# Linear layer fused by batch with the preparation of the second attention, bias as three bf16 rows, queries split from latents

## The edit

`lora_linear` and `second_prepare` become one stage, `lora_and_second_prepare`, in which each batch has statistics of its own. The bias of the linear layer is cut into three bf16 rows at the start of the kernel; a product of them with ones opens the accumulation, in place of additions on GpSimd. In the split the query products contract the latents `x @ W_q` (64 rows, kept twice, on partitions 0 to 63 and 64 to 127), which a "latent" unit makes for each half; ScalarE makes all three casts of every unit. In the last stage the first products (`spread`, `project`) of all batches are issued ahead of the second transposes (`turn`). Cut to its core:

```diff
@@ start of the kernel
-            lora_b = lb("lora_b", [P, D])
+            lora_b = lb("lora_b", [1, BANK])
+            lora_b_row = lb("lora_b_row", [1, 3, BANK], BF16)
...
-                    sp.dma_start(lora_b[:], t["lora_b"].to_broadcast([P, D])).then_inc(lora_loaded, 16)
+                    sp.dma_start(lora_b[:], t["lora_b"]).then_inc(lora_b_in, 16)
+                    sp.wait_ge(lora_b_cut, 5)
+                    sp.dma_start(lora_b_dram, lora_b_row[:].rearrange("p r n -> p (r n)")).then_inc(lora_b_out, 16)
+                    sp.wait_ge(lora_b_out, 16)
+                    sp.dma_start(lora_b_parts[:], lora_b_dram.rearrange("p (r n) -> (p r) n", r=3)).then_inc(lora_b_out, 16)
...
+                @block.gpsimd
+                def _(pool):
+                    pool.wait_ge(lora_b_in, 16)
+                    nc.gpsimd.tensor_copy(lora_b_row[:, 0, :], lora_b[:]).then_inc(lora_b_cut, 1)
+                    pool.wait_ge(lora_b_cut, 1)
+                    nc.gpsimd.tensor_tensor(lora_b_rest[:], lora_b[:], lora_b_row[:, 0, :], ALU.subtract).then_inc(lora_b_cut, 1)
...
@@ cut_units
+            def latent(n):
+                return units[n][1]["kind"] == "latent"
...
                         if n < NU:
                             b, job, half = units[n]
                             if n >= WHOLES:
-                                wait_part2(pe, n - WHOLES)
+                                if latent(n - WHOLES):
+                                    pe.wait_ge(latents_copied, halves(n - WHOLES + 1))
+                                else:
+                                    pe.wait_ge(part2_done, cuts(n - WHOLES + 1))
+                            if job["of_latents"]:
+                                pe.wait_ge(latents_copied, halves(n))
                             if rope(n):
                                 wait(pe, partner_done, ropes(n) - TURNS + 1)
-                                nc.tensor.matmul(partner(n), job["w_partner"], job["x"](b, half), start=True, stop=True)
+                                nc.tensor.matmul(partner(n), job["w_partner"], job["x_partner"](b, half), start=True,
+                                                 stop=True)
...
                 def _(dve):
-                        m = n - SECOND_LAG - 1
-                        if m >= 0 and not rope(m):
-                            dve.wait_ge(part1_off, m + 1)
-                            nc.vector.tensor_copy(part(m, 2), whole(m)).then_inc(part2_content, 1)
...
                 def _(act):
                     for n in range(NU + 2):
-                        if n < NU:
-                            wait(act, parts_out[n % DEPTH], sent(n) * 16)
+                        if n < NU and latent(n):
+                            b, job, half = units[n]
+                            act.wait_ge(projected, n + 1)
...
+                            nc.scalar.copy(latents[:, halves(n) % 2, :], whole(n)).then_inc(latents_copied, 1)
...
                         m = n - 2
-                        if 0 <= m and rope(m):
-                            act.wait_ge(part1_off, m + 1)
-                            nc.scalar.copy(part(m, 2), whole(m)).then_inc(part2_rope, 1)
+                        if 0 <= m and not latent(m):
+                            act.wait_ge(part1_off, cuts(m + 1))
+                            nc.scalar.copy(part(m, 2), whole(m)).then_inc(part2_done, 1)
@@ second_out_and_lora
                         def make(b):
...
+                            for h in range(2):
+                                nc.tensor.matmul(bank(MADE + h), ones_3[:], lora_b_parts[:], start=True, stop=False)
                             for k in range(TB):
                                 last = nc.tensor.matmul(big[:, MADE + k // 4, (k % 4) * D:(k % 4 + 1) * D],
-                                                        xn_t[:, b % 2, k * P:(k + 1) * P], weff[:], start=True, stop=True)
+                                                        xn_t[:, b % 2, k * P:(k + 1) * P], weff[:], start=False,
+                                                        stop=(k % 4 == 3))
                             last.then_inc(made, 1)
-                        for b in range(2):
+                        for b in range(B):
                             out.spread(pe, b)
                             out.project(pe, b)
-                        for b in range(B):
-                            turn(b)
-                            if b + 2 < B:
-                                out.spread(pe, b + 2)
-                                out.project(pe, b + 2)
-                            make(b)
+                            if b >= 2:
+                                turn(b - 2)
+                            if b >= 3:
+                                make(b - 3)
+                        turn(2)
+                        make(1)
+                        turn(3)
+                        make(2)
+                        make(3)
...
                     def _(dve):
...
                         out.normalize(dve, 0)
...
+                        for b in range(B):
+                            if b + 2 < B:
+                                out.invert(dve, b + 2)
                             out.add(dve, b)
                             mid.moments(dve, b)
+                            if b + 1 < B:
+                                out.normalize(dve, b + 1)
+                            if b >= 3:
+                                add(b - 3)
                             mid.offset(dve, b)
-                            add(b - 2)
-                        for b in range(B - 2, B):
+                        for b in range(1, B):
                             add(b)
@@ lora_linear and second_prepare go, this comes
+        def lora_and_second_prepare():
...
+                TURNS = [("x", 0), ("x", 1), ("x", 2), ("x", 3), ("y", 0), ("y", 1), ("kv", 0), ("y", 2), ("kv", 1),
+                         ("y", 3), ("kv", 2), ("kv", 3)]
+                MADE, LATENT, IDLE = 2, 6, 7
+                VALUES = MADE
...
+                    def _(act):
...
+                        normalize_x(0)
+                        normalize_x(1)
+                        copy_x(0)
+                        normalize_x(2)
+                        copy_x(1)
+                        normalize_x(3)
+                        copy_x(2)
+                        copy_x(3)
+                        act.wait_ge(weights_in, 16 * len(loads))
+                        normalize_y(0)
+                        normalize_y(1)
+                        copy_y(0)
+                        copy_y(1)
+                        normalize_y(2)
+                        copy_kv(0)
+                        copy_y(2)
+                        normalize_y(3)
+                        copy_kv(1)
+                        copy_y(3)
+                        copy_kv(2)
+                        copy_kv(3)
...
+                    def _(pe):
...
+                        def values(b):
+                            pe.wait_ge(copied, turn_no("kv", b) + 1)
+                            if b == 0:
+                                pe.wait_ge(added, B)
+                            else:
+                                pe.wait_ge(value_copied, b * NG)
...
+                        turn_x(0)
+                        turn_x(1)
+                        make(0)
+                        turn_x(2)
+                        make(1)
+                        turn_x(3)
+                        make(2)
+                        make(3)
+                        pe.wait_ge(weights_in, 16 * len(loads))
+                        turn_y(0)
+                        turn_y(1)
+                        latent(0)
+                        latent(1)
+                        turn_kv(0)
+                        turn_y(2)
+                        latent(2)
+                        values(0)
+                        turn_kv(1)
+                        turn_y(3)
+                        latent(3)
+                        values(1)
+                        turn_kv(2)
+                        values(2)
+                        turn_kv(3)
+                        values(3)
...
+                    def _(dve):
+                        def add(b):
...
+                            after.moments(dve, b)
+                        def squares(b):
+                            dve.wait_ge(latent_ready, b + 1)
...
+                            nc.vector.tensor_copy(kv[:, b % 2, :], bank(LATENT, TB * KV)).then_inc(latent_copied, 1)
...
+                    def _(pool):
+                        def power_kv(b):
+                            pool.wait_ge(kv_chain, (b + 1) * KV_STEPS)
+                            nc.gpsimd.tensor_tensor(kv_rms[:, rows_of(b)], kv_ms[:, rows_of(b)], minus_half[:, rows_of(b)],
+                                                    ALU.pow).then_inc(kv_pow, 1)
...
+                def query_rope(g):
```

(113 more changed lines are left out.)

429 lines of the change are left out of this document (170 added, 259 removed).

## What the kernel has to compute

```python
def _L1_ffn_ref(hidden_states, W, b, lora_down, lora_up, down_aux, up_aux):
    lilora_weight = up_aux @ (lora_up @ (lora_down @ down_aux))
    base = jnp.einsum('bsi,oi->bso', hidden_states, W) + b
    delta = jnp.einsum('bsi,oi->bso', hidden_states, lilora_weight)
    return base + ALPHA * delta

def _L1_attn_ref(x, W_kv, g_kv, W_kdec, W_vdec, W_q, W_qdec, W_krope, W_qrope, W_o):
    kv_c = x @ W_kv                                    # 128 -> 32
    kv_c = kv_c * rsqrt(mean(kv_c * kv_c, -1) + EPS) * g_kv
    q_c = x @ W_q                                      # 128 -> 64
    k_content, v = heads(kv_c @ W_kdec, 8), heads(kv_c @ W_vdec, 8)
    q_content = heads(q_c @ W_qdec, 8)
    k_rope, q_rope = heads(x @ W_krope, 32), heads(q_c @ W_qrope, 32)   # 16 heads
    q_rope, k_rope = _apply_rope(q_rope, cos, sin), _apply_rope(k_rope, cos, sin)
    q = jnp.concatenate([q_content, q_rope], axis=-1)
    k = jnp.concatenate([k_content, k_rope], axis=-1)
    ...                                                # causal softmax attention
    return out @ W_o

x = x + 0.5 * _L0_ffn_ref(_layernorm(x), ...)
x = x + _L0_attn_ref(_layernorm(x), ...)
x = x + 0.5 * _L0_ffn_ref(_layernorm(x), ...)
x = x + 0.5 * _L1_ffn_ref(_layernorm(x), ...)
x = x + _L1_attn_ref(_layernorm(x), ...)
x = x + 0.5 * _L1_ffn_ref(_layernorm(x), ...)
```

## Where the time went without the edit

| | before |
|---|---|
| time, median of 3 runs | 2293.21 us (2292.27 to 2296.92) |
| profiled execution | 2290.82 us, span 2289.0 us |
| PE / DVE / ACT / POOL busy, share of the span | 82% / 70% / 58% / 8% |
| first statistics operation of `lora_linear` | at 1258.27 us |
| last addition of `lora_linear` | 1291.26 us, 1.23 us long |
| statistics of `second_prepare` ready (`shift`) | at 1304.83 us |
| copies of the multiplied query weights | 1309.81 to 1311.0 us |
| granted clock, 1290 to 1330 us and 1330 to 1370 us | 0.54 and 0.59 |
| split, 1400 to 1440 us: PE / DVE / ACT busy of 40 us, clock | 37.02 / 29.95 / 26.40 us, 1.00 |
| starts of the partner products of three successive rope units | 1424.57, 1426.72, 1428.87 us |
| last loads issued by the last stage, first reciprocal | at 2217.43 us, 2220.51 us |
| additions of the projection in the last stage (L1483) | at 2231.28, 2240.09, 2252.70, 2266.39 us |

### One profiled run, no edit

One profiled execution on the slowest core, in us unless ns is written; L12 is line 12 of the kernel. 1 busy time (PEld: TensorE's weight loads), 2 busy tenths in 40 slices (PEclk: granted clock), 3 DMA queues, 4 the chain that ended last, 5 costly groups with the idle time before them and its releaser, 6 DMA issues. The chain is left out here.

```text
span 2289.0 us, 32505 instructions
## 1 busy us (share of the span) xinstructions
PE 1873.5 (82%) x10986; PEld 838.7 (37%) x10997; DVE 1598.5 (70%) x2688; ACT 1335.3 (58%) x2745; POOL 192.3 (8%) x393
## 2 busy tenths in 40 slices
PE   0663769999999999969566379994799999999975
PEld 0453412222222222236355363331244444444434
DVE  5895669999999999644697427774366666666625
ACT  1542627888888888835453336661355656565642
POOL 2002300000000000012000300001000000000002
PEclk9876769999999999979787559996799999999987
DMA  1000140101010010020000105555434333333221
GB/s 50 1 1 28 42 98 17 34 20 34 20 30 24 19 33 20 8 56 1 1 0 1 35 0 166 172 173 151 117 83 121 98 120 104 115 113 109 74 50 37
DMA packets 81486, 135.90 MB, mean 59 GB/s; under 512 B 16696, under 2 KB 66254, under 8 KB 73632
## 3 DMA queue, kind: packets, MB, share of 16 engines
q1 hardware_dynamic: 77772, 132.56, 20.3%
q10 hardware_dynamic: 3552, 1.32, 0.3%
HBM read 88.44 MB, written 45.38 MB: 58 GB/s over the span
## 5 line engine op out<-in xcount | busy, mean ns | idle before, releaser
L1405 ACT ACTIVATE p_probs<-banks 128x512 f32<-128x512 f32 (+3 forms) x1792 | 875.2, 554 | 332.4 <-PE banks L1306 321.9
L1306 PE MATMUL banks<-p_q,p_k 51*128 51x512 bf16 (+8 forms) x2560 | 709.0, 353 | 19.7 <-issue 7.1
L1362 DVE TENSOR_REDUCE p_rowmax<-banks 128x1 f32<-128x1024 f32 x512 | 603.5, 1220 | 51.6 <-PE banks L1282 36.7
L1282 PE MATMUL banks<-p_k,p_q 48*128 48x512 bf16 (+4 forms) x1792 | 529.4, 371 | 55.6 <-DMA p_k<-second_k_parts 23.0
L1366 DVE CUSTOM_DVE_ANT_0 p_masked_scores<-banks,p_unmasked 128x896 f32<-128x896 f32 (+7 forms) x512 | 380.7, 757 | 249.4 <-issue 191.7
L1324 PE MATMUL banks<-p_probs,p_v 128*32 128x512 f32 (+3 forms) x3584 | 433.1, 560 | 6.2 <-ACT p_outs L1375 5.4
L1306 PEld LDWEIGHTS banks<-p_q,p_k 51*128 51x128 bf16 (+2 forms) x2560 | 232.6, 97 | 507.1 <-ACT p_probs L1405 330.7
L1282 PEld LDWEIGHTS banks<-p_k,p_q 48*128 48x128 bf16 (+1 forms) x1792 | 130.1, 97 | 203.6 <-DVE p_rowmax L1362 67.7
L1324 PEld LDWEIGHTS banks<-p_probs,p_v 128*32 128x32 f32 x3584 | 73.9, 108 | 135.7 <-issue 84.8
L1311 PE MATMUL banks<-mask_kq,ident_bf 128*128 128x128 bf16 x512 | 111.3, 221 | 0.0
L638 PE MATMUL banks<-ident,p_h_u 128*128 128x128 f32 (+1 forms) x192 | 45.2, 425 | 80.0 <-DVE p_h_u L585 80.0
(11 more groups left out here) (209 smaller groups left out, 2030.2 us busy)
## 6 DMA issues: line engine op xcount, KB each, us to landing
p_q<-second_q_parts SPq DMA_DIRECT2D x96, 320.0 KB
p_k<-second_k_parts SPq DMA_DIRECT2D x96, 320.0 KB
second_k_parts<-p_parts SPq DMA_DIRECT2D x32, 384.0 KB, 3.0
second_q_parts<-p_parts SPq DMA_DIRECT2D x32, 384.0 KB, 3.3
attention_out<-p_outs SPq DMA_DIRECT2D x256, 18.0 KB
p_k<-first_k_parts SPq DMA_DIRECT2D x64, 64.0 KB
p_rows<-attention_out SPq DMA_DIRECT2D x32, 128.0 KB, 5.0
first_k_parts<-p_parts SPq DMA_DIRECT2D x32, 96.0 KB, 1.9
```

The source lines that it names most:

```text
L1282: last = nc.tensor.matmul(big[:, find_bank(i, n) + half, 0:w], operand(qe, s, 0, j, r, q0, q0 + P), operand(ke, s, 0, j, r, c0, c0 + w), s ...
L1306: last = nc.tensor.matmul(big[:, score_bank(slot), c0 - half * BANK:BANK], operand(ke, s, c, j, r, kt * P, (kt + 1) * P), operand(qe, s, c ...
L1362: nc.vector.tensor_reduce(rowmax[:, x, at:at + 1], src[:, 0:w], AX.X, ALU.max, negate=True).then_inc(found, FOUND)
L1405: nc.scalar.activation(probs[:, n % PROBS, heads[u % HG], c0:BANK], big[:, score_bank(slot), c0:BANK], ACT.Exp, scale=scale).then_inc(exp_ ...
```

## Expected

TensorE was taken to bound the split; no single bound was named for the whole kernel. 2293 - 31 (fused stage) - 23 (split) - 6 (last stage) = 2233 us, stated as 2237 us for bubbles; range 2222 to 2256 us.

## Measured

Change in run time: -2.4%.

The change made the kernel 53 us faster: 2239.68 us (median of 4 runs, 2237.6 to 2241.62) against 2292.9 us before, a ratio of 0.9764 with a 95% interval of 0.9747 to 0.9781. The time before is the median of 4 runs here. The profiled execution took 2237.6 us.

What follows compares the result with a forecast made beforehand.

Steps and rivals of the forecast that it cites:

- The sum of 8 x 2.15 + 2 x 1.28 = 19.8 us: Split: TensorE's time for a half, eight rotated units at 2.15 us and two others near 1.28 us; the rest is waiting.
- Two query products on separate row halves: Split: the two query products use separate halves of the array's rows and partly overlap, about 0.4 us a unit.
- The split was to gain 23 us: Split, 182.6 us to its last cast: a half goes from 22.8 to about 19.8 us, 23 us less in all.
- The fused stage was to take 76 us: Linear layer and second attention's preparation, 107.5 us: fused by batch, waits overlap and work falls away, about 31 us less.
- The last stage was to gain 6 us: Last stage: projections come ahead of second transposes and wait less, 6 us less.
- The bias rows at the start: Start of the kernel: the bias rows hide behind the quantization, 0 us.
- The four steps: Whole kernel: fused stage 31 us less, split 23 us less, last stage 6 us less, bias rows at the start 0 us.
- The 4 us set aside for bubbles: Whole kernel: since bubbles are usually left, the forecast was raised from the sum of 2233 us to 2237 us.
- The strongest way to the other side: Split: queries wait every half for latents, ScalarE bounds, split grows 35 us, kernel 2300 us; chance of slower 0.02.

## Review

### Why the prediction was right

The kernel went from 2292.9 to 2239.68 us; 2237 us was forecast, with a range of 2222 to 2256 us. The main causes of the 53 us are two. First, the linear layer and the preparation of the second attention are one stage in which batches overlap: it takes 24.0 us less, of which 18.6 us come from the fusion, since the same work in two stages took 102.07 us and fused 83.48 us; the other 5.4 us come from work that is no longer done. Second, the third cast of the content units moved from VectorE to ScalarE: 17.2 us of the 20.5 us that the split gained, since with this cast moved alone the split took 172.46 us instead of 189.64 us, and the kernel was 20 us faster than before (2295.68 to 2275.65 us).

- The split was to be bounded by TensorE, with waits for VectorE's late cast of content units: right. The sum of 8 x 2.15 + 2 x 1.28 = 19.8 us was met within 0.3 us (20.06 us a half) once the cast alone was moved, with TensorE busy for 40.00 of 40 us.
- Two query products on separate row halves were to overlap in part, 0.4 us a unit. They overlap wholly, so the 0.4 us was mis-sized: with both on the same rows a unit takes 2.45 us, with the rows apart 1.6 us (successive units start at 1360.51 and 1362.11 us). Of these 0.85 us the use of 64-row products costs 0.3 us, since a unit of 128-row ones takes 2.15 us. The four query units of a half take 6.67 us instead of 8.6 us, 0.48 us a unit. VectorE needs 1.93 us for its three passes over such a unit (first passes at 1419.10, 1421.03 and 1422.96 us) and falls behind, while TensorE runs on at 1.6 us; VectorE catches up in the units of keys, where it waits 1.4 us twice. Most of the saving is taken back by the latent product of 0.86 us and by the two content units, which next to 64-row products take 3.43 us instead of 2.78 us. A half took 19.64 us where 19.8 us were forecast, and 20.06 us with the cast alone moved. The Trainium skill says the same of the two halves ("TensorEngine Tiling (Array Packing)", "Key Properties"): tiles work independently, and changing the tiling mode drains the array. The trace agrees: starts 0.01 us apart, and 0.31 instead of 0.21 us after a change of mode.
- The split was to gain 23 us up to its last cast. Measured so it went from 182.6 to 164.5 us, 18.1 us less; the other 2.4 us lie in the way from the last cast to the attention's first load (7.06 and 4.64 us), which the forecast did not count. It took 22.8 us for a half, an average with start and end, where a steady half was 22.28 us.
- The fused stage was to take 76 us, by the new order with the durations of before and TensorE partly at its lower clock: the step that was most off. It took 83.48 us, so the gain was 24.0 us and not 31 us. Which duration or wait was counted too short is not shown. TensorE's granted clock was 0.63 over the stage and 0.57 in its last 24 us, and it was 0.57 already in the last 23 us of the preparation before. What the low clock costs where it holds can be read in the stage itself: a group of 16 product records with `weff` took 3.68 us at a granted clock of 0.53 and 2.05 us at 1.00. In the last 24 us TensorE also stands idle for 5.3 us, in waits of 1.1 to 1.8 us for ScalarE's copies and for the end of the stage.
- The last stage was to gain 6 us from the order, with the projections ahead of the second transposes: the size was right (6.65 us), the reason only half, since the bias pass that left GpSimd was counted as nothing there. Before, a GpSimd pass of 2.34 us over 128x1024 began 0.06 us ahead of VectorE's `shift` of 8 columns, which then took 2.30 us instead of 0.17 us, on the chain between the statistics and the normalization. With the old order and the bias in the matmul the stage took 68.05 us, with the new order and the bias on GpSimd 67.32 us, with both 66.09 us (64.61 to 66.09 us in four kernels), with neither 72.74 us.
- The bias rows at the start were to hide behind the quantization, 0 us: wrong, the kernel lost 2.3 us there. They are ready in time (the last load is issued at 26.38 us), but while GpSimd cuts them, VectorE's operations stretch. The weights' last addition starts at 34.91 to 35.21 us in the six profiled kernels that cut the bias and at 32.51 and 32.61 us in the two that do not. Before, then VectorE and GpSimd after:

```profile
19.80 1.32 DVE L311 TENSOR_TENSOR w_u<-w,w_inv 128x1120 f32<-128x1120 f32 x1
21.16 0.74 DVE L312 TENSOR_SCALAR w_e<-w_u 128x1120 uint32<-128x1120 uint32 x1
21.93 0.75 DVE L313 TENSOR_SCALAR w_e<-w_e 128x1120 f32<-128x1120 f32 x1
```

```profile
19.71 1.14 POOL L383 TENSOR_TENSOR lora_b_rest<-lora_b,lora_b_row 1x512 f32<-1x512 f32 x1
19.80 2.23 DVE L314 TENSOR_TENSOR w_u<-w,w_inv 128x1120 f32<-128x1120 f32 x1
20.91 1.58 POOL L385 CAST lora_b_row<-lora_b_rest 1x512 bf16<-1x512 f32 x1
22.07 1.03 DVE L315 TENSOR_SCALAR w_e<-w_u 128x1120 uint32<-128x1120 uint32 x1
23.13 1.57 DVE L316 TENSOR_SCALAR w_e<-w_e 128x1120 f32<-128x1120 f32 x1
```

  These three and the next addition (1.61 instead of 1.32 us) sum to 2.3 us. The Trainium skill has this on the page "SBUF — State Buffer", "SBUF: two separate sides": VectorE, in an operation with two SBUF inputs or in one of its two-port modes, and GpSimd lock a shared pair of ports, and whoever comes second waits for the whole instruction. The trace agrees here (the subtraction on GpSimd ends at 20.85 us, and 20.85 + 1.32 us is within 0.2 us of the end of VectorE's product at 22.03 us) and at the 2.30 us shifts, the last of which ends at 2274.23 us, where GpSimd's pass ends at 2274.21 us.
- The second attention, whose code is the same, took 4.6 us less in the profiled execution; nothing was forecast. Over all eight profiled kernels it took between 651.87 and 660.87 us; the longest is that of the kernel before, and the one with the cast alone moved, whose stages in front are otherwise the same, took 654.96 us. In the two compared the granted clock was 0.81 before and 0.85 after in the same stretch of 100 us near its start. So this part is taken as chance between executions and not counted as a gain; why it varies is not shown.
- That the total came within 3 us is in part luck. The four steps were to give 60 us and gave 48.9 us (24.0 + 20.5 + 6.7 - 2.3). The 4 us set aside for bubbles and the 4.6 us of the second attention cover most of the 11 us between.
- The strongest way to the other side, queries that wait for latents in every half with ScalarE as the bound, did not come: from 1400 to 1440 us, in the split, ScalarE is busy for 32.4 us and TensorE for 39.1 us.

What stays open: how much of the fused stage's 7.5 us over the forecast is the lower granted clock and how much the waits between batches. No kernel was tried that keeps TensorE busy there.

### What to carry to other kernels

When the bound engine's products sum to less than a period takes, look for the one small operation that frees its buffer late, and move only that: the third cast of two units in ten was worth 17.2 us here, the new way to make queries 3.4 us. Products of 64 rows paid only with the partner on the other 64 rows: two of them one after the other made a unit of 2.45 us, two of 128 rows a unit of 2.15 us. And a pass on GpSimd is not free when VectorE has a small operation on the chain: the small one can wait for all of the large one.

### What the runs showed of the hardware

- Waits can cost more than themselves. With the third cast of content units back on VectorE, TensorE waited for it twice a half, 0.97 and 1.76 us. After the longer wait the granted clock fell to between 0.50 and 0.62 (1432.4 to 1436.0 us) and was back near 1.00 behind that; it was 0.93 over 24 us. The split grew by 35.6 us, where the waits sum to about 22 us (8 x 2.73). Not every wait does this: in the kernel before TensorE waited 0.69 us once and 0.99 or 1.21 us once in a half, and the granted clock stayed at 1.00. The Trainium skill's page "TensorE: Matmul & The Clock Gate", section "A second HAM failure mode: psum-queue depth-cycling", describes short idle stretches between groups of matmuls that make the clock go back and forth between its levels. The trace agrees for the waits of 0.97 and 1.76 us, and not for those of 0.69 and 1.21 us.
- Two 64-row fp32 products of 512 columns on separate row halves started 0.00 to 0.01 us apart and cost no more than one (1.06 us to the start of what follows, 1415.99 to 1417.05 us, where a single 32-row product takes 1.05 us, 1414.40 to 1415.45 us); one after the other on the same rows they cost 0.85 us more a unit (2.45 against 1.60 us).
- A VectorE operation on 128x8 elements took 0.17 us alone and 2.30 us when a GpSimd pass over 128x1024 had begun 0.06 us ahead of it. GpSimd operations on a single partition (1x512) stretched VectorE operations too: 1.32, 0.74, 0.75 and 1.32 us became 2.23, 1.03, 1.57 and 1.61 us.
